# First attention core: three score banks, one output bank, stacks filled a stage earlier, and an interleaved output stage

**Profile.** The page is one execution under the profiler, slowest core; times in us unless marked ns, Lnnn a source line. Parts: engine busy times, 40 slices in busy tenths (PEclk is TensorE's granted clock), DMA queues, the critical chain, the costliest instruction groups (busy, mean ns, idle before and its releaser), DMA issues. The chain is left out here.

```text
span 3761.0 us, 67325 instructions
## 1 busy us (share of the span) xinstructions
PE 3125.0 (83%) x25048; PEld 1700.5 (45%) x25109; DVE 2367.9 (63%) x5084; ACT 1842.6 (49%) x3309; POOL 970.5 (26%) x797
## 2 busy tenths in 40 slices
PE   5748888884859999887779978999889888989899
PEld 2213333331327655565322225765445444544676
DVE  5557777772656455464679973225888888888322
ACT  3214555553226432254369962443555556565444
POOL 1007888885000122200000000000222222222100
PEclk8769999997769899998589987999899999999999
DMA  4112323221023100032422210005534334222000
GB/s 144 47 52 76 105 76 107 74 100 29 16 61 125 46 1 1 1 136 74 145 87 65 67 51 19 1 4 195 112 83 101 93 86 103 81 82 77 28 9 12
DMA packets 213106, 260.58 MB, mean 69 GB/s; under 512 B 44637, under 2 KB 163897, under 8 KB 210470
## 3 DMA queue, kind: packets, MB, share of 16 engines
q1 hardware_dynamic: 212823, 256.78, 22.8%
HBM read 200.66 MB, written 56.55 MB: 68 GB/s over the span
## 5 line engine op out<-in xcount | busy, mean ns | idle before, releaser
L1169 POOL TENSOR_TENSOR l0aa_e<-l0aa_e,l0aa_et 128x512 f32<-128x512 f32 x432 | 538.3, 1273 | 142.8 <-ACT l0aa_e L1311 142.7
L2447 ACT ACTIVATE l1ba_sg<-l1ba_sg,l1ba_mn 128x128 f32<-128x128 f32 (+7 forms) x512 | 393.3, 769 | 245.9 <-DVE l1ba_mn L2499 244.8
L1342 DVE TENSOR_REDUCE l0aa_low<-l0aa_pP 128x8 f32<-128x1024 f32 x288 | 342.2, 1220 | 164.0 <-PE l0aa_pP L1193 163.2
L2499 DVE CUSTOM_DVE_ANT_0 l1ba_sg<-l1ba_pS,l1ba_tab 128x128 f32<-128x128 f32 (+7 forms) x512 | 368.9, 745 | 94.2 <-PE l1ba_pS L2387 71.5
L2508 DVE STREAM_TRANSPOSE l1ba_pT<-l1ba_sg 128x1024 f32<-128x1024 f32 (+3 forms) x344 | 367.1, 1067 | 37.2 <-PE l1ba_pO L2407 34.6
L1311 ACT ACTIVATE l0aa_e<-l0aa_pS 128x512 f32<-128x512 f32 x432 | 257.0, 595 | 263.7 <-PE l0aa_pS L1226 154.1
L319 PEld LDWEIGHTS f_pY<-l_w,f_hT 128*128 128x128 f32 x2048 | 268.0, 191 | 124.1 <-issue 118.8
L2407 PE MATMUL l1ba_pO<-l1ba_pT,l1ba_v 32*64 32x256 f32 x9216 | 314.0, 387 | 5.5 <-ACT l1ba_y L2462 4.6
L2335 POOL TENSOR_TENSOR l1ba_co<-l1ba_co,l1ba_rb 128x1024 f32<-128x1024 f32 x64 | 151.0, 2360 | 614.1 <-ACT l1ba_co L2455 549.1
L2864 ACT ACTIVATE l1aa_e<-l1aa_e 128x1536 f32<-128x1536 f32 x192 | 284.3, 1483 | 43.6 <-DVE l1aa_e L2905 25.9
L2387 PE MATMUL l1ba_pS<-l1b_k,l1ba_qs 64*128 64x384 f32 (+3 forms) x1024 | 259.2, 587 | 53.2 <-DVE l1ba_mn L2499 40.3
(11 more groups left out here) (402 smaller groups left out, 5191.5 us busy)
## 6 DMA issues: line engine op xcount, KB each, us to landing
f_wB<-l0f_weights SPq DMA_DIRECT2D x16, 2048.0 KB, 7.1
l1ba_rb<-l1b_rdd SPq DMA_DIRECT2D x64, 512.0 KB
l0aa_et<-l0a_table SPq DMA_DIRECT2D x16, 1536.0 KB
l1b_qd<-l1bp_part SPq DMA_DIRECT2D x64, 256.0 KB, 2.3
l1ba_qs<-l1b_qd SPq DMA_DIRECT2D x64, 256.0 KB
l0aa_et<-l0a_table SPq DMA_DIRECT2D x16, 512.0 KB
l1ba_tab<-l1b_table SPq DMA_DIRECT2D x32, 256.0 KB
l1ba_qs<-l1b_qd SPq DMA_DIRECT2D x64, 128.0 KB
```

The costliest lines, as they stand in the source:

```text
L1169: nc.gpsimd.tensor_tensor(es, es, t, ALU.mult).then_inc(multiplied, 1)
L1342: nc.vector.tensor_reduce(low1[:, t, :], pP[TURN[quad, t]][:].rearrange("p (u t) -> p u t", t=P), AX.X, ALU.min).then_inc(p1_low, 1)
L2447: nc.scalar.activation(row, row, ACT.Exp, bias=mn[:, r % 2, i + k:i + k + 1], scale=-1.0, accum_out=den[:, r % 2, i + k:i + k + 1]).then_i ...
L2499: nc.vector.tensor_tensor_reduce(row, scores, bias, 1.0, 3e38, ALU.add, ALU.min, mn[:, r % 2, h:h + 1]).then_inc(m_done, 1)
```

**Starting point.**

| what | value |
|---|---|
| time, median of three runs (lowest to highest) | 3766.33 us (3756.51 to 3766.95) |
| profiled execution, own time / span | 3762.81 us / 3761.0 us |
| busy over the span: PE, DVE, ACT, POOL | 83%, 63%, 49%, 26% |
| distance-table stage, first attention core, its output stage (us from the start) | about 118 to 217, 217 to 903, 903 to 1091 |

**Task.**

```python
attn = softmax(scores(q, k) + table(distance), causal)   # per head, 1024 x 1024
ctx = (attn @ v).transpose(0, 2, 1, 3).reshape(Bq, Sq, Dq)
attn_out = ctx @ out_w + out_b
h = _ln(x + attn_out, ln1_g, ln1_b)
ffn = jax.nn.gelu(h @ ffn_w1 + ffn_b1, approximate=False) @ ffn_w2 + ffn_b2
return _ln(h + ffn, ln2_g, ln2_b)
```

**Patch.**

- The second pass cycles through three PSUM banks instead of two and is issued two steps ahead.
- To make room, both halves of the queries are weighed into one bank: the values lie twice in a 32-column weight, once in columns 0 to 15 and once in columns 16 to 31, with zeros beside them. One copy per quad takes the bank out instead of two, and 16 smaller stores replace 8 per quad.
- The query and key stacks are allocated outside the core. The zero fills move from VectorE in the core to GpSimd in the table stage, where SyncE also loads the first three stacks.
- In the output stage the loop becomes straight code. VectorE alternates pieces of the second norm of group g-1 with pieces of the first norm of group g+1, and TensorE issues its matmuls in a matching order.

```diff
+STACKS, MAX_ROWS = 3, 96
+STACK_LOADS = 2 * 4 + 2
...
+def load_stack(sp, qs, ks, qd, kd, qm, km, quad, ready):
+
+    slot, b, h0 = quad % STACKS, quad // 4, quad % 4 * 4
+    for dst, dots, singles, lo in ((qs, qd, qm, 48), (ks, kd, km, 51)):
+        for j in range(4):
+            h = h0 + j
+            sp.dma_start(dst[0:48, slot, j, :], dots[b:b + 1, :, h * 8:(h + 1) * 8, :].rearrange("o s c t -> (o s) c t")
+                         ).then_inc(ready, 16)
+        sp.dma_start(dst[lo:lo + 3, slot], singles[b, :, h0:h0 + 4, :]).then_inc(ready, 16)
...
+    ROWS, LOW = 96, MAX_ROWS
+    SLOTS, E_SLOTS, RING = STACKS, 12, 3
...
-        vh = sb("vh", [P, 2, QUAD, U, 32])
+        vh = sb("vh", [P, 2, QUAD, U + U // 2, 32])
         e = sb("e", [P, E_SLOTS, GROUP])
-        co = sb("co", [P, 2, 2, GROUP])
+        co = sb("co", [P, 2, GROUP])
...
-        pS = [pb(f"pS{i}", [P, GROUP]) for i in range(2)]
-        pO = [pb(f"pO{i}", [P, GROUP]) for i in range(2)]
...
+        pS = [pb(f"pS{i}", [P, GROUP]) for i in range(RING)]
+        pO = pb("pO", [P, GROUP])
...
+            def refill(quad):
+                sp.wait_ge(s2_done, (quad - SLOTS + 1) * STEPS)
+                load_stack(sp, qs, ks, qd, kd, qm, km, quad, stack_in[quad % SLOTS])
...
-                sp.wait_ge(o_out, quad * 2 + 2)
+                sp.wait_ge(o_out, quad + 1)
                 for j in range(QUAD):
                     bh = quad * QUAD + j
-                    for dst, lo, n in ((cx[bh * HD:(bh + 1) * HD, :], 0, HD), (den[bh:bh + 1, :], HD, 1)):
-                        sp.dma_start(dst, co[j * 32 + lo:j * 32 + lo + n, par].rearrange("p a t -> p (a t)")).then_inc(sent[par], 16)
...
+                    for half in (0, 1):
+                        t, lo = slice(half * GROUP, (half + 1) * GROUP), j * 32 + half * 16
+                        sp.dma_start(cx[bh * HD:(bh + 1) * HD, t], co[lo:lo + HD, par, :]).then_inc(sent[par], 16)
+                        sp.dma_start(den[bh:bh + 1, t], co[lo + HD:lo + HD + 1, par, :]).then_inc(sent[par], 16)
...
             load_table(0)
-            load_stack(1)
             send_rows(0)
-            load_stack(2)
...
-                        load_stack(quad + 2)
+                        refill(quad + 2)
...
+                if t == 0 and quad >= SLOTS:
+                    pe.wait_ge(stack_in[slot], 16 * STACK_LOADS * (quad // SLOTS))
...
-                if n >= 2:
-                    g, before = (n - 2) // QUAD, (n - 2) % QUAD
+                if n >= RING:
+                    g, before = (n - RING) // QUAD, (n - RING) % QUAD
...
-                        pe.wait_ge(o_out, quad * 2 - 1)
-                if b == 6 and quad:
-                    pe.wait_ge(o_out, quad * 2)
+                        pe.wait_ge(o_out, quad)
...
-                        ins = nc.tensor.matmul(pO[half][32 * j:32 * j + 32, 0:w], vh[:, quad % 2, j, kb, :],
-                                               e[:, (g * QUAD + j) % E_SLOTS, at:at + w], start=(kb == 0),
-                                               stop=(kb == (6, 3)[half]), skip_group_check=True)
+                        ins = nc.tensor.matmul(pO[32 * j:32 * j + 32, 0:w], vh[:, quad % 2, j, half * U + kb, :],
+                                               e[:, (g * QUAD + j) % E_SLOTS, at:at + w], start=(b == 0),
+                                               stop=(b == NB - 1 and kb == 3), skip_group_check=True)
                 ins.then_inc(pv_done, 1)
...
-            second_pass(0)
+            for n in range(RING - 1):
+                second_pass(n)
             for n in range(N):
-                if n + 1 < N:
-                    second_pass(n + 1)
+                if n + RING - 1 < N:
...
+                for at, n, lo in ((0, U, 0), (U, U // 2, 16)):
+                    ins = nc.scalar.activation(vh[:, quad % 2, :, at:at + n, lo:lo + HD].rearrange("p j u d -> p u j d"),
+                                               v_all[:, 0:n, quad * (QUAD * HD):(quad + 1) * (QUAD * HD)].rearrange("p u (j d) -> p u j d", d=HD),
+                                               ACT.Copy)
+                ins.then_inc(v_ready, 1)
...
-                if quad and s == 1:
-                    out(quad - 1, 0)
                 if quad and s == 5:
-                    out(quad - 1, 1)
+                    out(quad - 1)
...
-            for lo, hi in ((32, 64), (64, P)):
-                nc.vector.memset(qs[lo:hi], 0.0).then_inc(zeroed, 1)
-                nc.vector.memset(ks[lo:hi], 0.0).then_inc(zeroed, 1)
...
+            qs, ks = (inner.enter_context(nc.sbuf_tensor(f"{tag}_{n}", [P, STACKS, 4, SEQ], BF16)) for n in ("qs", "ks"))
...
+            sp.wait_ge(zeroed, 4)
+            for dst, src in ((qs[51:54], "minus_ones"), (ks[48:51], "ones"), (ks[MAX_ROWS:MAX_ROWS + 3], "ones")):
+                sp.dma_start(dst.rearrange("p s j t -> p (s j) t"), D[src].unsqueeze(1).broadcast_to([3, STACKS * 4, SEQ])).then_inc(stacks_in, 16)
+            for quad in range(STACKS):
+                load_stack(sp, qs, ks, qd, kd, qm, km, quad, stacks_in)
...
+            sp.wait_ge(stacks_in, 16 * (3 + STACKS * STACK_LOADS))
...
+            pool.wait_ge(zero, 1)
+            for i, stack in enumerate((qs, ks)):
+                nc.gpsimd.memset(stack[32:64], 0.0).then_inc(zeroed, 1)
+                pool.wait_ge(zeroed, 2 * i + 1)
+                nc.gpsimd.memset(stack[64:P], 0.0).then_inc(zeroed, 1)
+                pool.wait_ge(zeroed, 2 * i + 2)
...
-        A_STEPS, B_STEPS = LN_STEPS + 3, LN_STEPS + 4
         block = ctx.enter_context(nc.Block())
-
-        def groups(eng, step):
-
-            with eng.Fori(0, BATCH - 1) as b:
-                for par in (0, 1):
-                    step(b * 2 + par, par, True)
-            step(GROUPS - 2, 0, True)
-            step(GROUPS - 1, 1, False)
...
+            for g in range(-1, GROUPS + 1):
+                power(SB, veB, roughB, g - 1)
+                power(SA, veA, roughA, g + 1)
...
-            make_h(0, 0)
-            groups(dve, step)
+            take_sums(0)
+            for g in range(-1, GROUPS + 1):
+                steps_A, steps_B = Steps(dve, stA, LN_STEPS + 3, g + 1), Steps(dve, stB, LN_STEPS + 3, g - 1)
+                if g >= 1:
+                    sum_B(g - 1, steps_B)
+                if g + 1 < GROUPS:
+                    projected(g + 1)
+                if g >= 1:
+                    ln_newton(nc, dve, SB, steps_B, roughB, g)
+                if g + 1 < GROUPS:
+                    sum_A(g + 1, steps_A)
+                if g >= 1:
+                    apply_B(steps_B)
+                if g + 1 < GROUPS:
+                    finish_A(g + 1, steps_A)
+                take_sums(g + 2)
+                if g >= 1:
+                    finish_B(g - 1, steps_B)
...
-            act.wait_ge(w_in, 16 * NW)
-            groups(act, step)
...
+                if g < GROUPS:
+                    pe.wait_ge(cg_in[g % 2], (g // 2 + 1) * 32)
+                    if g:
+                        pe.wait_ge(c_in, g)
+                    nc.tensor.matmul(pC[:], sel[:], dn[:, g % 2, :], start=True, stop=True).then_inc(c_done, 1)
...
-            groups(pe, step)
+            for g in range(GROUPS):
+                turn(g)
+                if g:
+                    turn_sums(g - 1)
+                project(g + 1)
+                hidden(g, 0)
+                hidden(g, 1)
+                turn_back(g + 1)
+                hidden(g, 2)
+                hidden(g, 3)
+                divisors(g + 2)
+                back(g)
+            turn_sums(GROUPS - 1)
```

More of the change, by code:

```diff
@@ L1010, in send_parts, with attention_two_pass @@
         sp.dma_start(dram[bass.ds(b, 1), pos:pos + n, :, cols].rearrange("o s p t -> p (o s) t"), src).then_inc(sent, 16)
-def attention_two_pass(nc, C, D, tag, qd, kd, qm, km, table, rows, v_all, cx, den):
+STACKS, MAX_ROWS = 3, 96
[8 more added lines that the diff above has]
+        sp.dma_start(dst[lo:lo + 3, slot], singles[b, :, h0:h0 + 4, :]).then_inc(ready, 16)
+def attention_two_pass(nc, C, D, tag, qs, ks, qd, kd, qm, km, table, rows, v_all, cx, den):
     HEADS, HD, QUAD, U = 64, 8, 4, SEQ // P
     QUADS = HEADS // QUAD
-    ROWS, LOW, ALL = 96, 96, P
-    SLOTS, E_SLOTS = 3, 12
+    ROWS, LOW = 96, MAX_ROWS
+    SLOTS, E_SLOTS, RING = STACKS, 12, 3
     BANKS = (((0, 0, 512, 0),), ((1, 0, 512, 0),), ((2, 0, 512, 0),), ((3, 0, 512, 0),), ((4, 0, 512, 0),),
@@ L1071, in attention_two_pass @@
         pP = [pb(f"pP{i}", [P, SEQ]) for i in range(2)]
[L1072 to L1075 removed]
+        pS = [pb(f"pS{i}", [P, GROUP]) for i in range(RING)]
+        pO = pb("pO", [P, GROUP])
+        const_in, ones_set, v_ready = sem("const_in"), sem("ones_set"), sem("v_ready")
         stack_in, rows_in = [sem(f"stack_in{i}") for i in range(SLOTS)], [sem(f"rows_in{i}") for i in range(SLOTS)]
@@ L1148, in _ @@
             for par in (0, 1):
-                sp.wait_ge(sent[par], QUADS // 2 * 2 * QUAD * 16)
```

(214 more changed lines are left out.)

9 lines of the change are left out of this document (1 added, 8 removed).

**Effect.** The kernel now needs 1.6% less time.

The changed kernel takes 3711.1 us (median of four runs, 3700.37 to 3715.74) against 3766.07 us: ratio 0.9838, 95% interval 0.9805 to 0.987. It is faster, by 55 us where 97 were forecast, and lies outside the range of 3640 to 3702 us. The profiled execution took 3700.37 us, the shortest of the four.

A forecast was written before the change was run, and what follows sets the result against it. The prediction took three stretches in series, core start, steady part and output stage, each to set the end directly. Its terms, 47 + 30 + 22 - 2 = 97 us saved, gave 3669 us, between 3640 and 3702.

The forecast's parts named there:

- The sum of 97 us: Whole kernel: 47 us at the beginning, 30 in the loop and 22 in the last stage, minus 2 for smaller stores.
- One reading behind the sum: GpSimd's 142.8 us idle before multiplications: about 97 lie before the first, some 45 are waits for an exponential inside the loop.
- Steady part: First to last multiplication: a third bank loosens score matmul from eviction, saving 30 of 45 us of waits.
- Start of the core: Up to GpSimd's first multiplication: zeroing and loads move under the table stage and less queueing follows, 47 us saved in all.
- The 38 us for memory fills and loads: First score matmul: starts at about 221 us instead of 259.9, with zeroing and loads under the table stage.
- The further 9 us: Before the first multiplication: second stack and row transfer no longer queue behind other loads, an estimated 9 us saved.
- Output stage: Eight groups after the core: alternating chains take about 17.5 us a group instead of some 20.4, 22 us less in all.
- The core's end: After the multiplications: the smaller stores add about 2 us.
- The feared slower kernel: One output bank stalls TensorE and GpSimd some 7 us at 16 quad boundaries, 112 us, about 3810 us; slower: chance 0.03.

**Why the prediction was wrong.**

The direction was right. The kernel is 1.5% faster by the medians (3766.07 to 3711.1 us), and the main cause is the output stage: alternating the two norm chains on VectorE, with TensorE's matmuls in a matching order, cuts it from 163.8 to 126.2 us. With the old order put back as straight code it takes 160.3 us, and the kernel 3746.4. The sum of 97 us failed at the core's start, which gave 26.7 us less than forecast, and in the steady part, which gave 23.8 less; the output stage gave 15.6 more and hid part of that.

One reading behind the sum was wrong as well. The forecast put 97 of the 142.8 us that GpSimd idles before its multiplications ahead of the first one, and 45 into the loop. But 97.5 us is what GpSimd idled before a fill at 217.7 us; the longest wait of its multiplications, the one ahead of the first, is 78.7, so 64 us lay in the loop (total, number and longest of these waits in the kernel before):

```profile
POOL l0aa_e L1169 <- ACT l0aa_e L1311: 142.7, 149, 78.7
```

- **Steady part: "a third bank loosens the tie between score matmul and eviction", 30 us forecast, 6.2 measured.** This is a step of reasoning that failed. GpSimd's waits in the loop were read as lack of buffers. They came from a ring through VectorE's program order: two reductions (2.36 us for the pair) stand between one table addition and the next, and TensorE waits for each addition before it feeds the next reductions, 4.09 us a group against 3.7 us of multiplications. With the third bank taken back the steady part is 601.5 us, with it 595.0. The forecast set busy sums side by side (TensorE 483 and VectorE 413 of 605 us) and concluded that neither limits; here a ring of two engines that wait for each other limited with both well below full. With the addition moved ahead of the second reduction, and with a subtraction that then stood behind GpSimd's multiplications moved to GpSimd, the steady part is 536.4 us and the kernel takes 3657.7; with the same and two banks, 539.1. With the addition moved alone it stays at 594.4 us.
- **Start of the core: 47 us forecast, 20.3 measured.** The 38 us for memory fills and loads were there, since the first score matmul needs 1.8 us from the core's start where it needed 42.2. But the forecast took GpSimd's idle table stage as free, and this step failed too: GpSimd's fills of 10.3 us held up two of VectorE's 0.23 us operations for 9.7 and 10.2 us, which lengthened that stage by 20 us. With the fills made to wait for that chain, the first multiplication comes at 258.3 instead of 277.9 us, and the kernel takes 3689.9 us. The Trainium skill, page "SBUF — State Buffer", section "Who interferes with whom", says that VectorE's scale operations (tensor_scalar) can take a pair of ports that GpSimd uses, when their operands meet certain conditions, and that the second to issue then stands still until the first has finished. By that rule the fills can block these operations, and the trace agrees: MAX8 took 0.17 us under the same fills, while the two scale operations lasted until a fill had ended.
- **The further 9 us, for a second stack and a row transfer that no longer queue,** came out as nothing: from the first score matmul to the first multiplication it was 38.3 us before and is 38.4 after. That stretch holds 28 first-pass reductions of 1.22 us, 34 us on VectorE, which no load shortens.
- **Output stage: 22 us forecast, 37.6 measured;** a term of the right mechanism that was sized too small. By the forecast's own measure, the stage's time over eight groups, a group takes 15.8 us where 17.5 were expected and 20.4 were read before; in the middle of the stage one group follows the other after 13.5 us, 19.1 before. VectorE's busy time stayed (99.5 to 98.6 us); what went is its waiting. The granted clock rose from 0.75 to 0.89, and hidden-layer matmuls fell from 913 to 642 ns in the mean; how much of the gain is the clock's was not separated, nor how much is TensorE's new order.
- **The core's end:** 2 us forecast for the smaller stores. From the last multiplication to the output stage's first sums it takes 2.9 us longer; the last quad's stores have been issued 5.1 us after the copy began, 2.7 before, so the stores account for 2.4.
- **The feared slower kernel,** with TensorE and GpSimd standing still for 7 us at each of the 16 quad boundaries because of the one output bank, did not come: with two score banks and the one output bank the steady part is 601.5 us, against 601.2 with two output banks in the kernel before.

**What to carry to other kernels.**

Before adding a buffer between two engines, follow one period through each engine's program and find the ring: if the consumer's order puts other work ahead of the eviction, moving that eviction forward can be worth more than the bank (58.6 us against 6.5 here, but only after a subtraction that GpSimd then held up was moved as well). Work put into an idle engine isn't free if it holds up a short chain on another engine (20 us here); check the neighbours' instructions in that stretch, not only the idle time. Two dependent chains on one engine in program order are worth alternating: here the waits vanished, not the work.

**What the runs showed of the hardware.**

A VectorE operation with both inputs in SBUF did not only wait for the GpSimd instruction beside it. With the table addition moved forward, GpSimd read SBUF in 24 back-to-back multiplications, and the 32x128 subtraction issued among the last of them stood 4.33 us, until the last had ended, while three more multiplications began; the longest of 16 took 11.0 us. In the changed kernel, where GpSimd pauses in most groups, the same subtraction took 0.47 us in the median (8.4 at most). The Trainium skill, page "SBUF — State Buffer", section "Summary: rules for kernel authors", says that the second to issue blocks until the first finishes; here it blocked until GpSimd paused, and the measurement decides. A GpSimd fill of 12288 bf16 elements per partition took 10.33 us, and one of 3072 f32 elements 2.66 us: the time goes by elements, 0.84 and 0.87 ns, not by bytes. VectorE had filled the same stacks in the kernel before as 6144 elements of uint32, in 5.18 us.
